# The recurrent weights of an LSTM in tiles of 64 columns in place of 32

### What does this kernel compute?

```python
def _L0_cond_ref(x, h0, Wx, Wh, b):          # Wx, Wh: 256 x 256
    xW_t = jnp.swapaxes(jnp.einsum('ntd,dh->nth', x, Wx) + b, 0, 1)
    def step(prev_h, xw):
        next_h = jnp.tanh(prev_h @ Wh + xw)
        return (next_h, next_h)
    _, h_t = jax.lax.scan(step, h0, xW_t)
    return jnp.swapaxes(h_t, 0, 1)

def _L1_cond_ref(x, h0, Wx, Wh, b):          # Wx, Wh: 256 x 1024
    xz = jnp.einsum('ntd,dk->ntk', x, Wx) + b
    def step(carry, xz_t):
        prev_h, prev_c = carry
        z = xz_t + prev_h @ Wh
        ai, af, ao, ag = jnp.split(z, 4, axis=1)
        i, f, o, g = sigmoid(ai), sigmoid(af), sigmoid(ao), jnp.tanh(ag)
        next_c = f * prev_c + i * g
        next_h = o * jnp.tanh(next_c)
        return ((next_h, next_c), next_h)
    _, hs = jax.lax.scan(step, (h0, jnp.zeros_like(h0)), jnp.swapaxes(xz, 0, 1))
    return jnp.swapaxes(hs, 0, 1)

x = x + _L0_cond_ref(x, cond_1024, L0_cond_Wx, L0_cond_Wh, L0_cond_b)
x = x + _L1_cond_ref(x, cond_1024, L1_cond_Wx, L1_cond_Wh, L1_cond_b)
```

### Which lines change?

The recurrent weights of the second layer are laid out anew in memory, so that the 128 outputs of a block lie side by side (`by_gate`), and one product is two matmuls of 64 weight columns in place of four of 32. The results go to the same partitions and columns of PSUM. The scaling of two blocks follows the new layout (`scale_gate`). All other matmuls keep their 32 columns.

```diff
+WIDTH = 64
...
-        lstm_wh = sbuf("lstm_wh", [128, HALVES, TILES, GATES * F])
+        lstm_wh = sbuf("lstm_wh", [128, HALVES, GATES * HALVES, TILES * LANES])
...
+            def scale_gate(w, n, factor, signal):
+                nc.vector.tensor_scalar(w[:, n], w[:, n], factor, None, ALU.mult).then_inc(signal, 1)
...
-                            scale(lstm_wh[:, k], n, n + 1, 2.0, lstm_wh_scaled)
+                            scale_gate(lstm_wh[:, k], n, 2.0, lstm_wh_scaled)
...
             def lstm_product(p, k, b, i):
 
-                n = FIRST[b] + i
-                for j in range(TILES):
-                    last = nc.tensor.matmul(gate_acc[LANES * j:LANES * j + LANES, b, BATCH * i:BATCH * i + BATCH],
-                                            lstm_wh[:, k, j, LANES * n:LANES * n + LANES], lstm_h[:, p % RING, k],
-                                            start=False, stop=True, skip_group_check=True,
-                                            tile_position=(0, LANES * j))
+                for first in range(0, TILES * LANES, WIDTH):
+                    dims = slice(first, first + WIDTH)
+                    last = nc.tensor.matmul(gate_acc[dims, b, BATCH * i:BATCH * i + BATCH],
+                                            lstm_wh[:, k, FIRST[b] + i, dims], lstm_h[:, p % RING, k],
+                                            start=False, stop=True, skip_group_check=True, tile_position=(0, first))
                 return last
...
+    def by_gate(w):
+
+        w = w.reshape(128, HALVES, TILES, GATES * HALVES, LANES)
+        return w.swapaxes(2, 3).reshape(128, HALVES, GATES * HALVES, TILES * LANES)
...
-        "lstm_wx": weights(L1_cond_Wx), "lstm_wh": weights(L1_cond_Wh),
+        "lstm_wx": weights(L1_cond_Wx), "lstm_wh": by_gate(weights(L1_cond_Wh)),
```

### Where does the old version spend its time?

The page is one execution under the profiler, slowest core; times in us unless marked ns, Lnnn a source line. Parts: engine busy times, 40 slices in busy tenths (PEclk is TensorE's granted clock), DMA queues, the critical chain, the costliest instruction groups (busy, mean ns, idle before and its releaser), DMA issues.

```text
span 506.8 us, 87083 instructions
## 1 busy us (share of the span) xinstructions
PE 474.1 (94%) x39640; PEld 408.8 (81%) x39640; DVE 379.8 (75%) x3180; ACT 300.4 (59%) x1810; POOL 58.6 (12%) x261
## 2 busy tenths in 40 slices
PE   7489999999999999999999999999999999999997
PEld 3378888888888888888888888888888888888886
DVE  5247778777777777777777887777777777777776
ACT  3236666666666666666666666666666656666655
POOL 2001111111111111111111111111111111111100
PEclk9759999999999999999999999999999999999999
DMA  8200000000000000000000000000000000000000
GB/s 268 118 10 11 16 14 11 17 16 12 14 17 13 11 17 14 11 17 16 12 14 17 14 11 17 16 9 16 17 11 14 17 14 12 16 17 11 13 17 11
DMA packets 29180, 11.62 MB, mean 23 GB/s; under 512 B 28208, under 2 KB 28480, under 8 KB 28736
## 3 DMA queue, kind: packets, MB, share of 16 engines
q1 hardware_dynamic: 28824, 11.06, 8.3%
q10 hardware_dynamic: 296, 0.01, 0.0%
HBM read 6.86 MB, written 2.10 MB: 18 GB/s over the span
## 4 chain that ended last, share of the span: by engine, by line
PE 84%; DVE 8%; issue 3%; ACT 3%; DMA 1%; SPq 0%; ACTq 0%; DVEq 0%
PE gate_acc L450 56%; PE rnn_acc L408 15%; PE x_acc L408 12%; ACT gates L241 3%; DVE terms L321 2%; DVE gate_acc L307 2%; DVE lstm_h L335 1%; DVE bank L326 1%; DMA b_parts<-b_split 1%; DMA biases<-biases_dram 1%; DVE rnn_turned L286 0%; SPq L156 0%; DVE biases L361 0%; DVE b_split L359 0%; ACT rnn_h L235 0%
## 5 line engine op out<-in xcount | busy, mean ns | idle before, releaser
L450 PEld LDWEIGHTS gate_acc<-lstm_h,lstm_wh 128*32 128x32 f32 x32768 | 313.0, 110 | 77.9 <-DVE lstm_h L335 70.1
L450 PE MATMUL gate_acc<-lstm_h,lstm_wh 128*32 128x8 f32 x32768 | 334.8, 179 | 22.9 <-DVE lstm_h L335 17.3
L241 ACT ACTIVATE gates<-gate_acc 128x24 f32<-128x24 f32 x512 | 97.8, 191 | 125.3 <-PE gate_acc L450 92.9
L321 DVE SCALAR_TENSOR_TENSOR terms<-gates 128x16 f32<-128x16 f32 x512 | 89.5, 175 | 93.1 <-ACT gates L241 87.1
L408 PE MATMUL rnn_acc<-rnn_wh,rnn_h 128*8 128x64 f32 (+3 forms) x4224 | 112.3, 224 | 3.0 <-ACT rnn_h L235 2.9
L202 POOL TENSOR_TENSOR x<-x_down,rnn_h 128x16 f32<-128x16 f32 x256 | 57.3, 224 | 431.1 <-DVE y_down L343 321.5
L326 DVE SCALAR_TENSOR_TENSOR bank<-terms 128x8 f32<-128x8 f32 x512 | 89.6, 175 | 9.1
L250 ACT ACTIVATE bank<-bank 128x8 f32<-128x8 f32 x512 | 83.0, 162 | 16.8 <-DVE bank L326 2.0
L335 DVE SCALAR_TENSOR_TENSOR lstm_h<-tanh_o,bank 128x8 f32<-128x8 f32 x512 | 83.3, 163 | 8.8 <-ACT bank L250 0.7
L246 ACT ACTIVATE tanh_o<-gate_acc 128x8 f32<-128x8 f32 x512 | 89.6, 175 | 0.1
L232 ACT ACTIVATE rnn_h<-rnn_turned 128x16 f32<-128x16 f32 x256 | 55.3, 216 | 50.8 <-DVE rnn_turned L286 32.1
(11 more groups left out here) (32 smaller groups left out, 72.7 us busy)
## 6 DMA issues: line engine op xcount, KB each, us to landing
x_mm<-x_dram SPq DMA_DIRECT2D x65, 32.0 KB, 1.7
x_mm<-x SPq DMA_DIRECT2D x64, 32.0 KB, 1.7
y_dram<-y_down SPq DMA_DIRECT2D x64, 32.0 KB, 1.5
x_down<-x_dram SPq DMA_DIRECT2D x1, 1888.0 KB, 7.4
lstm_wx<-lstm_wx_dram SPq DMA_DIRECT2D x1, 1024.0 KB, 7.4
lstm_wh<-lstm_wh_dram SPq DMA_DIRECT2D x1, 1024.0 KB, 9.3
rnn_wx<-rnn_wx_dram SPq DMA_DIRECT2D x1, 256.0 KB, 3.0
rnn_wh<-rnn_wh_dram SPq DMA_DIRECT2D x1, 256.0 KB, 3.3
```

What stands on the lines that cost most here:

```text
L241: nc.scalar.activation(gates[k][:, 0:IFG], gate_acc[:, IFG0 + k, 0:IFG * BATCH], TANH, scale=SUM_SCALE) \
L321: nc.vector.scalar_tensor_tensor(out=terms[k][:], in0=gates[k][:, 0:2], scalar=1.0, in1=gates[k][:, 2:4], op0=ALU.add, op1=ALU.mult).then_ ...
L450: last = nc.tensor.matmul(gate_acc[LANES * j:LANES * j + LANES, b, BATCH * i:BATCH * i + BATCH], lstm_wh[:, k, j, LANES * n:LANES * n + LA ...
```

### What were the times without the change?

| | before |
|---|---|
| median of 3 runs | 507.97 us (507.75 to 508.37) |
| the profiled execution, its time and its span | 508.6 us, 506.8 us |
| TensorE matmuls, busy | 474.1 us (94%), 39640 records |
| TensorE weight loads, busy | 408.8 us (81%), 39640 records |
| VectorE busy | 379.8 us (75%) |
| ScalarE busy | 300.4 us (59%) |
| GpSimd busy | 58.6 us (12%) |
| mean granted TensorE clock | 0.979 of full speed |

### What was predicted before the run?

It took TensorE's stream, and once in four steps the recurrence's latency, as the bound. Wider products (1.85 us for 1.19) plus 0.1 us for width changes averaged 0.71 us over 256 steps, 181 us more: 689 us, 8 in 10 between 600 and 745.

### Did it help?

Change in run time: +140.0%.

The changed kernel takes 1220.20 us (median of 4 runs, 1219.47 to 1220.98) against 508.17 us before (507.75 to 509.28): ratio 2.400, 95% interval 2.396 to 2.405. It is slower, as forecast, but by 712 us where 181 us were forecast, and far outside the forecast range of 600 to 745 us.

What follows compares the result with a forecast made beforehand.

Steps and rivals of the forecast that it cites:

- The direction: Whole kernel: slower with chance 0.80, faster 0.18, within 0.2% 0.02.
- TensorE's stream bounds the kernel: Second-layer loop: TensorE's stream bounds it, and once in four steps the recurrence's latency; recurrent products are 62.1% of the chain.
- the 9.3 ns in which one pair of weight load and matmul follows another: Recurrent products, 128 pairs a step in 1.19 us: four tiles load side by side, 37 ns a wave; issue isn't the limit.
- the wide products take 1.85 us in a step: Recurrent products with 64 columns: 32 waves a step, 1.6 to 2.0 us in place of 1.19, taken as 1.85.
- bounds for two tiles loading side by side: Recurrent products with 64 columns: a load takes 51 ns, a wave of two tiles 51 to 63 ns.
- going between the widths, twice a step, costs 0.1 us: TensorE in each step: changing between widths 32 and 64 may empty the array; 0.1 us allowed, an estimate.
- The sum, 0.71 us a step and 689 us: Whole loop: three steps in four gain 0.76 us in length, the fourth 0.55; 0.71 on average, 256 steps, 181 us more.
- The way to a faster kernel: Recurrent products: 9.3 ns is each float32 pair's cost at any width; products 0.6 us a step, kernel about 390 us; faster 0.18.

### Why was the prediction right in direction and wrong in size?

The main cause of the measured outcome is in two parts. At full clock the wide products of a step take 1.99 us in place of about 1.19, since two tiles load side by side in place of four. And TensorE's clock, which both kernels lose at about 18 us, from 2.4 to 1.2 GHz, comes back at about 38 us in the kernel before and never in the changed one; that makes the wide products 3.52 us, 1.77 times as long, and the other matmuls on TensorE up to twice as long (the input product's 0.85 us in place of 0.43). Held at full clock, by moving four times the columns, the wide kernel took 711.9 us: some 204 us of the loss go to the width (711.9 - 508) and some 508 us to the clock (1220.2 - 711.9). By groups of four steps, 10.79 us in place of 7.40, the width costs 217 us in 64 groups; the other 13 us are what the kernel before lost at its start, at half clock and with TensorE partly idle, and the wide kernel at full clock did not. The split is as exact as that run is a stand-in for the changed kernel at full clock; that run was executed once, and its products' 1.99 us agree with the 2.04 us of the one wide step that was seen at full clock with nothing added.

**The direction.** Right, and not by luck: held at full clock the wide kernel is slower too, and its 711.9 us lie in the forecast range. The 1220.2 us do not.

**That TensorE's stream bounds the kernel.** Right: afterwards the chain of waits lies on it for 99%.

**That the 9.3 ns in which one pair of weight load and matmul follows another are the time of loads, four tiles at once, and not of issue.** Right as far as the widths show it. With the new memory layout and tiles of 32 the kernel took 507.7 us, so only the width matters. At half clock one tile of 128 columns takes 217 ns, two tiles of 64 take 110 ns for their two, and four of 32 take 55.6 ns for their four (1.78 us a step): 1.7 ns a column of one tile in all three, with 128 columns done each time. At full clock the wide ones take 62 ns for two (2 x 31.1), the narrow ones 37 ns for four. The Trainium skill, "TensorEngine Tiling (Array Packing)", section "Tiling Modes", says that different tiles can run weight load and matmul in parallel. The traces agree: at half clock these times halve each time the tiles are doubled. That a narrow record of 109 ns is followed by the next in 9.3 ns shows overlap too, but not how many tiles load at once.

**That the wide products take 1.85 us in a step, estimated between 1.6 and 2.0.** Right at full clock: 1.99 us, at the upper end. The forecast's bounds for two tiles loading side by side, 51 to 63 ns, held the measured 62 ns.

**That going between the widths, twice a step, costs 0.1 us.** About right: with the output gate alone wide at full clock, the 16 narrow records behind it took 0.35 us in place of 0.26, and the change the other way is about 0.05 us, an estimate.

**The sum, 0.71 us a step and 689 us.** Here it failed. Every duration in it was read from rows at full clock, and was used as if the change could not move the clock. At full clock the sum is good (711.9 us measured against 689; a step 0.85 us longer, 3.39 / 4, where 0.71 were forecast, mostly since the products took 1.99 us and not 1.85). The term that was missing is the clock, put at no change without a reason: a step takes about 4.7 us, not 2.6 ((1219.2 - 17.2) / 256 = 4.70). The page before gave the hint: its slices of the granted clock begin 9, 7, 5, so the kernel had lost the clock once, at 18 us, and had been at half until about 38 us. Its own rows from there give the price of half clock. The narrow products of one step took 1.88 us in place of 1.13 to 1.19, and the first layer's 16 records behind a step's products 0.47 us in place of 0.28:

```profile
34.49 0.47 PE rnn_acc L408 x16
34.96 1.88 PE gate_acc L450 x126
```

The range had to hold that case. That the changed kernel would fall into it could not be read from this page.

**The way to a faster kernel.** The forecast gave 0.18 to the case that the 9.3 ns are a cost of each pair whatever its width, priced at about 390 us (256 steps, each about 0.5 us shorter, make 380). It did not come about: a wide pair takes 31.1 ns at full clock.

**What the clock follows.** The change alone, met at full clock and with nothing added, lost it: in a run of 24 narrow groups, 16 wide ones and 24 narrow, the clock was 1.00 until the wide products began at 206.8 us, fell at 211 us, within the second wide step, stood at 0.50 for the rest of the wide stage and rose again in the narrow one (696.6 us in all). So it is the wide products, and not the kernel's start, that keep the clock down. By its records TensorE was busy without a break from 206.8 us on, through the fall and to 500 us. The Trainium skill, "TensorE: Matmul & The Clock Gate", section "HAM oscillation — how this bites in real kernels", puts the loss of the clock to idle gaps of TensorE. By the busy time of the traces that does not hold here: busy without a break for the 4.2 us before the fall, and in the changed kernel busy 1160.00 of 1160 us at half clock. What the clock counts as idle, no run shows.

**What stays open.** What it is in the wide stream that the clock reacts to. With four times the columns moved from the start the wide kernel kept full clock for its whole span, and with the same start but 8 columns moved it lost it by 20 us (one execution of each). Idle time ahead of the loop does not by itself explain who lost it: from 14 to 18 us TensorE was busy 1.80 of 4 us in the kernel that kept the clock, and 1.84 and 1.63 us in the kernels before and after, which lost it. But where the wide stream had already lost the clock, four times the columns did not bring it back in 16 groups (1222.5 us in all, half clock). With only the output gate's products wide the kernel stayed at half clock (903.3 us), and with four times the columns moved besides, and the longer matmuls at the start, it came back by 30 us. These runs do not tell whether the kernel that kept the clock would keep it every time, and none shows why it was kept where it would not have been won back.

### What carries over to other kernels?

Where weight loads bound a stream of small float32 matmuls, count the tiles that load side by side, not the instructions: half the records in the double width took 1.7 times as long here at full clock. Before a change to TensorE's mix of loads and matmuls, look at the row of the granted clock: if the kernel has ever dropped to half in it, price the new kernel at both levels. An unchanged group of matmuls, read before and after, shows at once that the clock has changed (here the input product, 0.43 and 0.85 us). Do not divide the changed group by its factor: the narrow products lost a factor of 1.5 to the clock (1.78 to 1.19 us) and the wide ones 1.77 (3.52 to 1.99), so the width costs 1.7 times at full clock and 2.0 times at half, where the division gives 1.5.

### What did the runs show of the hardware?

- A float32 weight load with the matmul of 8 columns behind it costs 1.7 ns a column of its tile at half clock, whether 32 columns (55.6 ns), 64 (110 ns) or 128 (217 ns), with the four, two or one tiles that fill 128 columns side by side. At full clock 64 columns cost 62 ns and 32 cost 37 ns, 0.8 ns a column with some 11 ns over. The Trainium skill, "TensorE: Matmul & The Clock Gate", section "LDWEIGHTS (loading the stationary operand)", has a load's time go by its columns as P/1.2 ns; the slope of 0.8 ns a column at full clock agrees, and at half clock the runs show twice that.
- A TensorE that is busy without a break, by its records, can stand at 1.2 GHz for over a millisecond (1160 us of the changed kernel).
- The same instructions, all tiles wide and 32 columns moved, ran at full clock in one kernel, 1.99 us of products a step, and at half clock in a stage of another, 3.56 us; they differ in the clock at which the stream was met (one execution of each).
- Moving 32 columns in place of 8 cost next to nothing: with narrow tiles a group took 7.43 us in place of 7.40, and the wide products of a step took 3.56 us in place of 3.52 at half clock.
